# Which engine issues what in the expert halves: scatters one per tile, and the rows' last columns loaded by GpSimd

**Profile.** The page is one execution under the profiler, slowest core; times in us unless marked ns, Lnnn a source line. Parts: engine busy times, 40 slices in busy tenths (PEclk is TensorE's granted clock), DMA queues, the critical chain, the costliest instruction groups (busy, mean ns, idle before and its releaser), DMA issues.

```text
span 1175.4 us, 41818 instructions
## 1 busy us (share of the span) xinstructions
PE 949.5 (81%) x14928; PEld 812.5 (69%) x14928; DVE 917.0 (78%) x2840; ACT 744.4 (63%) x1751; POOL 550.5 (47%) x611
## 2 busy tenths in 40 slices
PE   1309999999468999999999899998852699999981
PEld 1209998999456777777777677776642599899871
DVE  6977885555359999999989998899778488656765
ACT  3436655666358888888877888787532375566540
POOL 4842776333323445444444443444357367733331
PEclk9999999999869999999999999999865699999996
DMA  9974676544335566666656665565524357755976
GB/s 268 283 212 83 148 160 151 104 104 100 99 65 108 114 119 119 125 121 115 113 108 123 121 124 110 109 119 93 92 59 127 78 129 148 173 113 124 198 156 233
DMA packets 205963, 154.25 MB, mean 131 GB/s; under 512 B 122753, under 2 KB 172929, under 8 KB 205633
## 3 DMA queue, kind: packets, MB, share of 16 engines
q0 software_dynamic: 41952, 72.86, 30.3%
q1 hardware_dynamic: 155744, 71.33, 26.9%
q10 hardware_dynamic: 8064, 7.38, 2.3%
HBM read 41.37 MB, written 56.10 MB: 83 GB/s over the span
## 4 chain that ended last, share of the span: by engine, by line
PE 33%; DVE 30%; issue 12%; DMA 9%; SPq 7%; POOL 4%; ACT 4%; DVEq 0%; POOLq 0%; ACTq 0%
PE bank L769 13%; PE bank L782 13%; DVE lake L1035 7%; SPq L702 4%; DVE arena L1096 3%; DMA lake<-turned_y 2%; DVE q_ L1015 2%; PE bank L1425 2%; DVE lake L1041 2%; DMA X<-yg 2%; POOL disp L656 2%; ACT lake L1305 2%; DVE lake L1075 2%; DMA ychosen<-arena,didx 1%; SPq L704 1%
## 5 line engine op out<-in xcount | busy, mean ns | idle before, releaser
L769 PE MATMUL bank<-arena,weights 128*128 128x128 f16 x3744 | 241.0, 222 | 56.6 <-DMA arena<-disp 54.0
L769 PEld LDWEIGHTS bank<-arena,weights 128*128 x3744 | 226.1, 100 | 62.6 <-issue 59.8
L720 POOL DMA_INDIRECT ychosen<-arena,didx x156 | 157.9, 1012 | 224.7 <-ACT arena L829 145.0
L782 PE MATMUL bank<-weights,arena 128*128 x1872 | 230.3, 273 | 4.1 <-DVE arena L877 2.3
L818 ACT ACTIVATE arena<-bank 128x512 f32<-128x512 f32 x156 | 93.2, 597 | 190.8 <-PE bank L769 174.6
L872 DVE TENSOR_TENSOR arena<-arena 128x512 f32<-128x512 f32 x156 | 107.9, 692 | 130.4 <-ACT arena L818 126.3
L782 PEld LDWEIGHTS bank<-weights,arena 128*128 128x128 f16 x1872 | 177.2, 98 | 23.2 <-issue 4.7
L656 POOL DMA_INDIRECT disp<-lake,sloti x128 | 131.5, 1028 | 41.8 <-issue 36.6
L1035 DVE SCALAR_TENSOR_TENSOR lake<-lake,vec 128x128 f32<-128x128 f32 x480 | 128.7, 344 | 0.0
L1181 POOL DMA_DIRECT2D lake<-turned_y x32 | 27.8, 868 | 193.5 <-DMA turned_y<-lake 193.5
L877 DVE TENSOR_TENSOR arena<-arena 128x512 f16<-128x512 f32 x156 | 108.0, 693 | 5.3
(11 more groups left out here) (176 smaller groups left out, 1893.0 us busy)
## 6 DMA issues: line engine op xcount, KB each, us to landing
arena<-in_w SPq DMA_DIRECT2D x16, 512.0 KB, 11.0
yg<-ychosen SPq DMA_DIRECT2D x32, 256.0 KB, 2.8
X<-yg POOLq DMA_DIRECT2D x64, 128.0 KB, 3.6
arena<-lake SPq DMA_DIRECT2D x128, 64.0 KB, 3.3
lake<-lake POOLq DMA_DIRECT2D x32, 256.0 KB, 4.0
turned_y<-lake SPq DMA_DIRECT2D x128, 64.0 KB, 1.8
lake<-turned_y POOLq DMA_DIRECT2D x32, 256.0 KB, 4.2
lake<-ychosen SPq DMA_DIRECT2D x32, 256.0 KB, 4.0
```

Source lines behind the costliest of these rows:

```text
L720: pool.indirect_dma_start(ychosen, bass.IndirectOffsetOnAxis(ap=didx[:, t % NIDX:t % NIDX + 1], axis=0), ysb[n % YB][:, :], None).then_inc ...
L769: mm = pe.matmul(o, chunk(where, 2 * ("hl".index(w) * WN + c * HID + m * P), P), v, start=c == 0 and n_ == 0, stop=c == KD - 1 and n_ == 2)
L782: mm = pe.matmul(down_ps(n), x, chunk(where, 2 * ((2 + "hl".index(w)) * WN + c * D), D), start=c == 0 and n_ == 0, stop=c == KH - 1 and n_ ...
```

**Timings so far.**

- median of 3 runs: 1175.26 us (1174.82 to 1181.54)
- the profiled execution's own time: 1177.23 us
- its span, mean granted clock: 1175.4 us, 0.945
- first expert stage, halves one and two: about 84 to 310 us
- second expert stage, halves one and two: about 921 to 1151 us

**Computes.**

```python
x = L0_attn_x                                     # (4, 1024, 256) f32
x = x + 0.5 * ffn(layernorm(x))
x = x + mamba(layernorm(x))
x = x + 0.5 * ffn(layernorm(x))

def ffn(x):                                       # 8 experts, top 2, hidden size 512
    logits = einsum('btd,ed->bte', x, router_w)
    top_vals, top_idx = top_k(logits, 2)
    top_w = softmax(top_vals)
    h = square(relu(einsum('nd,edh->enh', x, w1)))
    y = einsum('enh,ehd->end', h, w2)
    return sum over the two chosen experts of top_w * y
```

**Patch.** From tile 5 on, GpSimd issues the 32 scatters of the second half one after each tile's store, so that the last one follows tile 34 instead of tile 29; before, they came in four bursts of eight, with two behind tile 5 and three behind tiles 11, 17 and 23. In the second half of each expert stage, from tile 8 on, GpSimd loads the tail, eight tiles ahead of its store, on two semaphores of its own; SyncE loads the transposed part alone there. GpSimd reads the row table for this itself, with the function that SyncE used. TensorE and VectorE wait for the new counts.

```diff
--- before.py
+++ after.py
@@ -666,18 +666,34 @@
 
         LATE = 18
 
+        def first_row(eng, words, q, t):
+
+            if t % THREE == 0 or not words:
+                words[0] = eng.value_load(tabi[q % 2][0:1, t // THREE:t // THREE + 1], min_val=0, max_val=UNITS ** THREE - 1)
+            unit = words[0] >> (UNITS.bit_length() - 1) * (t % THREE)
+            if t % THREE < THREE - 1:
+                unit = unit & (UNITS - 1)
+            reg = eng.alloc_register(f"row_{eng.engine.name}_{q}_{t}")
+            eng.reg_add(reg, eng.to_reg(eng.snap(unit * P)), 0)
+            return eng.snap(reg, donate=True, min_val=0, max_val=E * CAP + (SPARE - 1) * P)
+
+        def pool_tail(q, t):
+
+            return q % 2 == 1 and t >= XIN
+
+        def rows_in(q, t):
+
+            return sum(16 if pool_tail(j // TILES, j % TILES) else 32 for j in range(q * TILES + t + 1)
+                       if j % TILES % XIN == t % XIN)
+
+        def tails_in(q, t):
+
+            b = t // NTAKE
+            return sum(16 for j in range(q * TILES + min(NTAKE * b + NTAKE, TILES))
+                       if pool_tail(j // TILES, j % TILES) and j % TILES // NTAKE % 2 == b % 2)
+
         def experts_sync(sp, r):
             words = {}
-
-            def first_row(q, t):
-                if t % THREE == 0:
-                    words[0] = sp.value_load(tabi[q % 2][0:1, t // THREE:t // THREE + 1], min_val=0, max_val=UNITS ** THREE - 1)
-                unit = words[0] >> (UNITS.bit_length() - 1) * (t % THREE)
-                if t % THREE < THREE - 1:
-                    unit = unit & (UNITS - 1)
-                reg = sp.alloc_register(f"row_{q}_{t}")
-                sp.reg_add(reg, sp.to_reg(sp.snap(unit * P)), 0)
-                return sp.snap(reg, donate=True, min_val=0, max_val=E * CAP + (SPARE - 1) * P)
 
             for s in range(2 * TILES):
                 p, t = s // TILES, s % TILES
@@ -686,7 +702,7 @@
                     if p == 0:
                         pads(sp, q, range(0, E, 2))
                     sp.wait_ge(S("table"), q + 1)
-                at = first_row(q, t)
+                at = first_row(sp, words, q, t)
                 if t == 0:
                     sp.wait_ge(S("padded"), 16 * E * (q + 1))
                     sp.wait_ge(S(f"spare{p}"), 16 * SPARE)
@@ -701,19 +717,31 @@
                 i = t % XIN
                 sp.dma_start(xTh[i].rearrange("p (c t) -> p c t", t=P), disp[p][ds(at, P), 0:2 * D], transpose=True)\
                     .then_inc(S(f"xin_{i}"), 16)
-                sp.dma_start(xtail[i], disp[p][ds(at, P), 2 * D:ROW]).then_inc(S(f"xin_{i}"), 16)
+                if not pool_tail(q, t):
+                    sp.dma_start(xtail[i], disp[p][ds(at, P), 2 * D:ROW]).then_inc(S(f"xin_{i}"), 16)
                 if r and p and LATE <= t < LATE + HT:
                     if t == LATE:
                         all_stored(sp, 2)
                     combine_load(sp, t - LATE)
 
-        SEND_AT = {HG: 5, HG + 1: 11, HG + 2: 17, HG + 3: 23}
-        POOL_AT = {at + i * 7 // 8: ("sent", g, i) for g, at in SEND_AT.items() for i in range(2 * GT_)}
+        POOL_AT = {5 + i * 29 // 31: ("sent", HG + i // (2 * GT_), i % (2 * GT_)) for i in range(2 * GT_ * HG)}
 
         def experts_store(pool, r, routing):
             until(routing, ("power", NG - 1))
+            words = {}
             for s in range(2 * TILES):
                 q, t, n = 2 * r + s // TILES, s % TILES, 2 * r * TILES + s
+                if t + XIN < TILES and pool_tail(q, t + XIN):
+                    if t == 0:
+                        pool.wait_ge(S("table"), q + 1)
+                        pool.wait_ge(S("padded"), 16 * E * (q + 1))
+                        for j in range(HG):
+                            pool.wait_ge(S(f"scat_{j}"), 16 * 2 * GT_ * (q + 1))
+                    at = first_row(pool, words, q, t + XIN)
+                    pool.wait_ge(S("didx"), q * NTAKES + t // NTAKE + 1)
+                    hold(pool, "pool")
+                    pool.dma_start(xtail[t % XIN], disp[q % 2][ds(at, P), 2 * D:ROW])\
+                        .then_inc(S(f"tail_in{t // NTAKE % 2}"), 16)
                 pool.wait_ge(S("didx"), q * NTAKES + t // NTAKE + 1)
                 pool.wait_ge(S("ysb"), n + 1)
                 hold(pool, "pool")
@@ -755,7 +783,7 @@
 
             def up(s):
                 q, t, n = 2 * r + s // TILES, s % TILES, 2 * r * TILES + s
-                pe.wait_ge(S(f"xin_{t % XIN}"), 32 * (t // XIN + 1 + q * uses(XIN, t % XIN)))
+                pe.wait_ge(S(f"xin_{t % XIN}"), rows_in(q, t))
                 if n >= 2:
                     pe.wait_ge(S("hr"), n - 1)
                 x = xTh[t % XIN]
@@ -849,8 +877,11 @@
 
             def take(q, t0):
                 w = min(NTAKE, TILES - t0)
+                if pool_tail(q, t0):
+                    dve.wait_ge(S(f"tail_in{t0 // NTAKE % 2}"), tails_in(q, t0))
                 for t in range(t0, t0 + w):
-                    dve.wait_ge(S(f"xin_{t % XIN}"), 32 * (t // XIN + 1 + q * uses(XIN, t % XIN)))
+                    if not pool_tail(q, t):
+                        dve.wait_ge(S(f"xin_{t % XIN}"), rows_in(q, t))
                     if q or t >= NIDX:
                         n = (q, t - NIDX) if t >= NIDX else (q - 1, before_tile(NIDX, t))
                         n = n[0] * TILES + n[1]
```

**Forecast.** The prediction took TensorE to bound the kernel through both expert stages; 1175.3 - 5 (tails off SyncE) + 1.5 (GpSimd's loss) + 0.5 (scatters) gave about 1172 us, range 1163 to 1189.

**Outcome.** The kernel needs nearly the same time, 0.34% more.

| | before | after |
|---|---|---|
| median of 32 runs each | 1174.39 us (1168.22 to 1181.54) | 1178.32 us (1173.99 to 1183.07) |
| ratio, 95% interval | | 1.0034 (1.0023 to 1.0046) |
| the profiled execution's own time | 1177.23 us | 1177.2 us |
| its span, granted clock | 1175.4 us, 0.945 | 1175.2 us, 0.942 |

The account below looks back on a forecast made before the run.

Parts of the forecast that it names:

- TensorE bounds the expert stages at 2.65 us a tile: Both expert stages: 24 plus 12 matmuls per row tile, 2.65 us, 78 tiles in sequence; TensorE idles little, 3.1 and 5.7 us.
- The last half is held up by SyncE's queue: Last half: SyncE issues transpose, tail and combination load per tile; without tails some 2.2 us a tile, winning 4 to 7, say 5.
- a half in which TensorE already ran without a hole: Half two, 190 to 304 us: TensorE already runs at 2.65 us a tile, so moving the tails wins nothing.
- GpSimd just has room, and loses 1 to 2 us: GpSimd, tail loads: about 1.25 us each into 1.69 minus 0.30 us of idle time; just fits, likeliest 1 to 2 us lost.
- the rival that a tile costs GpSimd 2.97 us: GpSimd tiles: 2.97 instead of 2.65 us, up to 20 us over two halves, 1190 us total; slower by over 1% given 0.20.
- One scatter per tile removes the stalls of 3.1 and 1.1 us: GpSimd before the hand-overs: one scatter per tile, 2.54 us with its store, removes TensorE stalls of 3.1 and 1.1 us.
- The later hand-over: Start of second halves: last scatter near 195.5 us, rows landed near 201, wanted by 199; 2 to 3 us new stall per round.
- -3.5 and +0.5: Summed terms: tails win 5 us less 1.5 lost on GpSimd; scatters, stalls removed against later hand-over, add 0.5 us.

**Why the prediction was wrong: the hand-over it had seen was sized at less than half its price.**

The main cause of the measured 4.0 us loss: the last of the 32 scatters moved from behind tile 29 to behind tile 34, and the second half's first tile can't be loaded before all of them have landed. TensorE then stands still at the hand-over, 5.6 us in the first expert stage and 3.8 us in the second, and runs at half clock for some microseconds after each (granted clock 0.50 from 205 to 207 us and again from 1042 to 1044 us). With the scatters spread over tiles 5 to 29 instead, one or two behind a tile, and all else as in the change, the kernel took 1164.31 us instead of the 1172.58 of the kernel before on the same chip (ratio 0.9933), against 1.0034 for the change: the place of the last scatter costs 1.0%, about 12 us. Loading the tails by GpSimd wins 7.4 us of it back (with that alone and the scatters as before, 0.9937). The spread alone, with all tails on SyncE, costs 14.3 us (1.0122). The two ratios together would make 1.006, the change measured 1.0034; the interval of either (about 0.25% each way) covers that difference.

Point by point:

- **TensorE bounds the expert stages at 2.65 us a tile, and only its holes matter.** Right. In the first stage the change and the kernel whose last scatter follows tile 29 differ by 7.6 us, and the hole with its half clock, reckoned below, comes to 7.5.
- **The last half is held up by SyncE's queue, and without the tails it wins 4 to 7 us, say 5.** Right in mechanism, and just above its 4 to 7 in size: 7.1 us with the tails moved in the last half alone. The late idle time of 5.67 us fell to nothing, and the granted clock, 0.97 from 1080 to 1147 us before, stayed at 1.00. The forecast counted no clock; an estimate from that row is 0.03 times 67 us, about 2 us, beside the 5.67. Loading the tails there by GpSimd is worth all of the gain; in the first stage's half alone it gave nothing (1.0014, 0.9996 to 1.0031), as forecast for a half in which TensorE already ran without a hole.
- **GpSimd just has room, and loses 1 to 2 us.** It has room. A tail load takes 0.58 us there and fits beside a store of 0.99 us into 2.65 us, as these lines of the changed kernel's GpSimd show; 0.8 to 1.1 us stay ahead of each store:

```profile
240.25 0.99 POOL L748 DMA_INDIRECT ychosen<-arena,didx  x1 [1.08 <-issue]
241.52 0.58 POOL L743 DMA_DIRECT2D arena<-disp  x1 [0.29 <-issue]
242.90 0.99 POOL L748 DMA_INDIRECT ychosen<-arena,didx  x1 [0.80 <-issue]
243.89 0.58 POOL L743 DMA_DIRECT2D arena<-disp  x1
245.55 0.99 POOL L748 DMA_INDIRECT ychosen<-arena,didx  x1 [1.08 <-issue]
```

  The register work, put at 0.4 us, isn't counted as busy and can't be told from waiting in that rest. The stores follow each other at 2.65 us, so the rival that a tile costs GpSimd 2.97 us did not come about. Whether 1 to 2 us are lost the runs can't tell: they are as small as the interval of 0.9996 to 1.0031 above.
- **One scatter per tile removes the stalls of 3.1 and 1.1 us.** Partly: 3.06 us became 1.20 us in the first stage, and 1.12 stayed 1.14 us in the second (988 to 1010 us). It isn't quite one per tile: 32 scatters on tiles 5 to 34 leave two behind tiles 5 and 19. GpSimd still had no slack, with a scatter and a store every 2.65 us, nearly back to back up to the last scatter. In the kernel's time the smoothing by itself gave nothing that can be told from zero (0.9933 with the last scatter behind tile 29, 0.9937 with the bursts, tails on GpSimd in both).
- **The later hand-over (last scatter, then the first load of the second half, then its first matmul) costs 2 to 3 us of stall per round, that is per expert stage, so that the scatters come to about zero, perhaps plus 1.** This is the step that failed: the hole was 5.6 us in the first stage and 3.8 in the second. Three things were too small. The last scatter was put at 195.5 us, 3.5 us before TensorE wants the tile (199); it came at 197.61, 2.1 us before that time (199.7). Of the 1.4 us between, 0.7 are GpSimd's lag: the store ahead of that scatter starts 1.9 us after the down matmuls of its tile end, where the second store after it, which waits for its result alone, starts 1.2 us after them. From its issue to TensorE's start it was given 5.5 us (landed near 201) and it took 7.7: 3.1 us to land, 1.7 us to the start of SyncE's issue of the tail behind the transpose, 2.5 us until that landed, 0.4 us to the matmul. And the half clock after the hole was left out: 1.40 us in the up matmuls (2.74 instead of 1.34) and 0.5 us in the next down matmuls (1.81 instead of 1.31) in stage one. 5.6 + 1.9 is 7.5 us for the hole of stage one, where that stage is 7.6 us shorter in the kernel whose last scatter follows tile 29. In stage two it is 3.8 us and 1.8 more for the clock (2.49 instead of 1.34, and 1.98 instead of 1.31), where that stage is 6.3 us shorter.

The size of the whole, with the terms as measured: -7.4 us for the tails, +14.3 us for the spread alone, where -3.5 and +0.5 had been forecast. By these ratios the spread costs about 2 us more without the tails on GpSimd than with them (14.3 against 12), but the intervals are too wide to tell that from nothing. If it is real, a likely reason, argued only, is this: the half that SyncE limits starts with tiles loaded ahead, and a late hand-over takes that lead away. In the kernel with the spread alone TensorE waits 7.4 us for loads from 1050 to 1150 us, instead of 5.7 in the kernel before.

On the clock, the Trainium skill ("TensorE: Matmul & The Clock Gate", "What's actually happening") says that the slow state is the default and that activity releases it. The trace agrees: after the 5.6 us hole the granted clock is 0.50 from 205 to 207 us and, with matmuls running since 205.34, 1.00 from 209 to 211 us.

On the landing, the Trainium skill ("DMA: Bandwidth & Descriptors", "Anatomy of one DMA — SWDGE (gpsimd) path") gives a GpSimd transfer 2.0 us plus its bytes at 436 GB/s. For a scatter of 128 rows of 1036 bytes that page's figure makes an estimate of 2.3 us; the traces have 2.5 to 3.1 us, and the measurement decides.

**What to carry to other kernels.**

When work is woven into a loop to smooth an engine's load, look first at who waits for its last piece: here the five tiles that smoothing added behind the old end were dearer (12 us) than the bursts it smoothed. Count such a hand-over through every link (issue, landing, the next queue's issue, landing) from the place where the last piece is really issued, the lag of a fully loaded engine included, and add what the half clock costs behind the hole (here 1.9 us behind 5.6). Here the queue that limited one stage was relieved with profit in that stage alone.

**What the runs showed of the hardware that had not been expected.**

- The half clock followed the 3.8 us hole as well: in the second stage of the changed kernel the granted clock was 0.50 from 1042 to 1044 us.

```profile
1042.00:1044.00 2.00, 2.00 (x20) 1.95 (x19) 0.00 (x0) 0.00 (x0) 0.00 (x0) 0.50 0.26 41
```

- A plain load of 128 rows of 12 bytes keeps GpSimd 0.58 us, against 0.43 us that the same load takes in SyncE's queue; the transpose beside it is the dear one, 1.2 us.
